# Expert numbers kept in registers between a block's two weight loads, with new merge orders

### Which function is being tuned?

```python
logits = x @ router_w.T
routing_weights, selected = sparsemixer_eval(logits, JITTER_EPS)   # top 2 of 8
dense_w = dense_w.at[tok, selected[:, 0]].add(routing_weights[:, 0])
dense_w = dense_w.at[tok, selected[:, 1]].add(routing_weights[:, 1])
for e in range(E):
    h = jax.nn.silu(x @ w_gate[e].T) * (x @ w_up[e].T)
    out = out + dense_w[:, e:e + 1] * (h @ w_down[e].T)
...
x = _layernorm(x + _L0_attn_ref(x, ...), axis=-1)
x = _layernorm(x + _L0_ffn_ref(x, ...), axis=-1)
x = _layernorm(x + _L1_attn_ref(x, ...), axis=-1)
x = _layernorm(x + _L1_ffn_ref(x, ...), axis=-1)
x = _layernorm(x + _L2_attn_ref(x, ...), axis=-1)
x = _layernorm(x + _L2_ffn_ref(x, ...), axis=-1)
x = _layernorm(x + _L3_attn_ref(x, ...), axis=-1)
x = _layernorm(x + _L3_ffn_ref(x, ...), axis=-1)
```

### What does the change do?

The first call of `expert_of` for a block reads its number and keeps the register; the second call for the same block, of the other of the two weight loads, takes the register over. The five merge strings and the bank string are replaced by others of the same length; of each the first line is shown here, and of the lines left out most differ too, in parts.

```diff
 MERGE = dict(
     PE=(
-        "0000111002000000000000100022300000000000000002003311111113111111111111111111111011000001100112100020"
...
+        "0000111000002000000000000122300000000000000303000211111111111311111111111111101110000011001110202002"
...
     DVE=(
-        "0000000111001010100122222120001203033331000110031200032002223123111313131100111301110000000001022220"
...
+        "0000000111001000110122222100020102333331000301010031200023221211323111300111301311100001000000122200"
...
     ACT=(
-        "0010000000020000000001000000003111211111111111311111110101100000102020222022222222220000100002222200"
...
+        "0010000000020000000000001000300111112111111111111310111011000002010021220222222222222020002200002000"
...
     POOL=(
-        "0001100010222331111322200002333030000000011110010000000000000221212111112111000011333311111111113120"
...
+        "0001100001222331131100002222303330000000010110100100000000000221122111112111000011111111111131332322"
...
     SP=(
-        "0000000000000000000000000000000000010100101111111011111111111111111111111112112121222222221222222222"
...
+        "0000000000000000000000000000000000000011011111011111111111111111111111111112121121222222221222222222"
...
 BANK_OF = (
-    "0000000110234134230452677140632643634133441314621624621241631432123232342164136414632432426263242663"
...
+    "0000000112340134232405677142543524517147447174571235134314353427417474714372341413503253230250345405"
...
@@ -2697,8 +2697,14 @@
             }
             h_down = packs["ffn3"][:, 2 * E8 * FF3:2 * E8 * FF3 + E8 * 384]
 
-            def expert_of(k, j):
-                return sp.value_load(block_expert[0:1, k % STREAMS, j:j + 1], min_val=0, max_val=E8 - 1)
+            named = {}
+
+            def expert_of(k, st, j):
+
+                if (k, st, j) not in named:
+                    named[k, st, j] = sp.value_load(block_expert[0:1, k, j:j + 1], min_val=0, max_val=E8 - 1)
+                    return named[k, st, j]
+                return named.pop((k, st, j))
 
             def load_gu(k, st, i):
 
@@ -2712,7 +2718,7 @@
                     sp.wait_ge(*spent(q, u, unit_of(u, GU_ITEMS[u][v][-1])))
                 m = nf * rows
                 for j in GU_ITEMS[st][i]:
-                    e = expert_of(k, j)
+                    e = expert_of(k, st, j)
                     at = (j - GU_ITEMS[st][i][0]) * 256
                     sp.dma_start(w_gu[:, n % RING_W, at:at + 2 * m].rearrange("p (g n) -> p g n", g=2),
                                  sources[st][:, 0:2, bass.ds(e * m + (128 if st == "D2" else 0), m)]).then_inc(
```

More of the change, by code:

```diff
@@ L75 @@
     PE=(
-        "0000111002000000000000100022300000000000000002003311111113111111111111111111111011000001100112100020"
-        "2220220222222222222000001222222200000222002020202203233333331111103300110333333311113313313233333303"
-        "3333310111131110000101010101100100100000030022222112211222212012222222112211221221221212111111111100"
-        "0010012202200000000002333330330000000333330030000000000001203333300300033333333223222232221111210000"
+        "0000111000002000000000000122300000000000000303000211111111111311111111111111101110000011001110202002"
@@ L80 @@
+        "2102202222222222222220220000222222000100002020202203233333331111133113333033131010103133313332333333"
+        "0333310111131111101011110010000000222220000220000122212112032112222222221120222221121111110000100111"
+        "1111020020221100000002333330033000000333330030000000000001203333300300033333333223222232221111210000"
         "0000010000000112222231000101111010101022223131311111120011111111111111301111113022222211111111111111"
-        "1133013122121221122221231233333332333300002332330222222300001222122222222222121222220003322233233222"
@@ L82 @@
[L82 to L85, removed]
+        "1101212122121122221212333333230000020233332222223333300022233223222322222211222222001301333332222222"
@@ L86 @@
+        "2222222220002233223323223333231331111131310333333112333233333333333232333331101000000333333330000303"
+        "3013013100303033030000030000022032200120200230320200003020000300021212010111111013311132211213111111"
+        "1111111111233111133133333111311121112111333212212222212222222233232222222222222222322222323222222222"
+        "2233333333333333333333333333333333333333333333333333"
     ),
     DVE=(
-        "0000000111001010100122222120001203033331000110031200032002223123111313131100111301110000000001022220"
@@ L89 @@
-        "0220010122210000002200002002220033033111130111112123330321133011330301000300111111111111030330110012"
-        "2221222221020111011122112222222222222221122112100000000000000000202000020033330133333013012222332200"
+        "0000000111001000110122222100020102333331000301010031200023221211323111300111301311100001000000122200"
+        "2200222022100001020000012002220033033111111111321203233011333011330301000300111111111111110010222202"
+        "2222323103122111221112110222220222222022211200100000000000000011020020020033303133333013012222332200"
@@ L91 @@
         "3300003000000333323333333300003302300000111111120010000100101111111001002201100001101101000002131333"
[L92 to L95, removed]
+        "1111111111112233311111211111222222233300011111111111222222222122111221111122112212113300023200030030"
@@ L96 @@
+        "0022222222222200023322322220223320333330012222222220212233333333332223222332103323322320220031311111"
+        "1333333333333013133311130333331111001132023330331333003310113033200333122021322220013222222330230320"
+        "3231122112133111222312221333331331331333313213212320233322022333233322212212013333333332332332333333"
     ),
     ACT=(
-        "0010000000020000000001000000003111211111111111311111110101100000102020222022222222220000100002222200"
-        "0000000000220223233333103301311131331311331323333330330011113111111111100010101101100100000300211221"
@@ L100 @@
-        "2222122120222222221122222222222211211111111100100102000000000220000230033330003033300300200000001333"
+        "0010000000020000000000001000300111112111111111111310111011000002010021220222222222222020002200002000"
+        "1000000000220223233333133111113013131333013333233330330011113111111111111111100100000020002222202102"
+        "2012101312222222222222222222201121111110000101100100020100011220000230033330003033300300200000001333"
         "3333300333303333333322030202200221120011000000110010022111132110001001111000002221113111112011111101"
-        "1133031111111122211221112211111113303111212222222111222112133333333000023323222232212222221202122222"
@@ L103 @@
-        "2222003322232233222332012223233233333222223333222111133303333322333333333231333333030011000333333333"
-        "3313033333212223323330000200000220100000000333201111111111132311331131111131111332222212232222022222"
-        "3222222222323313333333333333333332333333"
+        "1133031111111122211221112211111110122212222211111222112133333000022333222222333233222223322210122222"
+        "2220013332223332222232022222232333323332223332321111133033333323333332333233331333311000003333333333"
@@ L106 @@
+        "0031300003330130000232220200333003020300212111110331321111111112131133331112311133222221222232222222"
+        "3222232222201333333333333333333333233333"
     ),
     POOL=(
-        "0001100010222331111322200002333030000000011110010000000000000221212111112111000011333311111111113120"
-        "2000222220211211222222222222220000000100000000011103333313332232233333333333333111111111111111112222"
-        "23333222220222222222222333330133333033333333333300001121111223000002222313111333312222233333"
-    ),
@@ L112 @@
-    SP=(
-        "0000000000000000000000000000000000010100101111111011111111111111111111111112112121222222221222222222"
-        "2222222222222223223233333323332333333333333333333333333333300003000000000000000000011111111111111111"
+        "0001100001222331131100002222303330000000010110100100000000000221122111112111000011111111111131332322"
+        "2222322002001111220222222222220000000000000000111103333333132232233333333333333111111111111111112222"
+        "23333222220222222222222333330333330133333333333300001211111202300022223311113333012222233333"
+    ),
@@ L115 @@
+    SP=(
+        "0000000000000000000000000000000000000011011111011111111111111111111111111112121121222222221222222222"
+        "2222222222222223322233333332332333333333333333333333333333300000000000030000000000011111111111111111"
         "1111112222222222222222222222233333333333333333333333000000000000000000000000000000000001001010111111"
-        "1101111111111111111111111111112221222222222221222222222222222222222322323233333332333333333333333333"
+        "1111111011111111111111111112112122222122222222222222122222222222222322323233333332333333333333333333"
@@ L120 @@
 BANK_OF = (
-    "0000000110234134230452677140632643634133441314621624621241631432123232342164136414632432426263242663"
[L122 to L130, removed]
```

(10 more changed lines are left out.)

### What did one profiled run look like?

The page is one execution under the profiler, slowest core; times in us unless marked ns, Lnnn a source line. Parts: engine busy times, 40 slices in busy tenths (PEclk is TensorE's granted clock), DMA queues, the critical chain, the costliest instruction groups (busy, mean ns, idle before and its releaser), DMA issues.

```text
span 1222.5 us, 19615 instructions
## 1 busy us (share of the span) xinstructions
PE 950.6 (78%) x5900; PEld 659.0 (54%) x5900; DVE 761.3 (62%) x2435; ACT 612.8 (50%) x1170; POOL 402.5 (33%) x443
## 2 busy tenths in 40 slices
PE   0276587885664858888999899899999999877681
PEld 0276566674543644464544465445535588766681
DVE  6775334464474578557786686868866686574442
ACT  0023243655353526588676766466566465344340
POOL 1434441345354353314124222025200313315222
PEclk9997687887787968698979899888978899889786
DMA  7156453544313200210010311000031147547672
GB/s 288 53 176 182 148 163 108 151 141 125 96 39 100 72 18 6 86 53 18 7 31 18 87 40 54 1 1 1 12 91 37 41 134 222 147 130 223 194 222 61
DMA packets 134520, 115.51 MB, mean 94 GB/s; under 512 B 11400, under 2 KB 130192, under 8 KB 134128
## 3 DMA queue, kind: packets, MB, share of 16 engines
q1 hardware_dynamic: 124704, 95.24, 26.9%
q0 software_dynamic: 6144, 12.60, 3.5%
q10 hardware_dynamic: 3568, 6.43, 1.5%
HBM read 95.08 MB, written 21.11 MB: 95 GB/s over the span
## 4 chain that ended last, share of the span: by engine, by line
PE 52%; DVE 15%; ACT 8%; issue 6%; POOL 5%; SPq 4%; another core or an unknown queue 4%; DMA 4%; ACTq 1%; POOLq 0%; DVEq 0%
PE bank L655 10%; PE bank L973 10%; PE bank L597 7%; PE bank L701 4%; PE bank L996 4%; ACT L2090 3%; SPq L2701 2%; PE bank L604 2%; DMA x_group<-x_slots 2%; PE bank L740 2%; POOL x_slots L2561 2%; PE bank L670 2%; PE bank L586 2%; PE bank L963 1%
## 5 line engine op out<-in xcount | busy, mean ns | idle before, releaser
L655 PE MATMUL bank<-xt_group,w_gu 128*128 128x128 f32 (+1 forms) x1440 | 214.2, 301 | 37.8 <-ACT xt_group L2150 16.1
L655 PEld LDWEIGHTS bank<-xt_group,w_gu 128*128 128x128 f32 (+1 forms) x1440 | 196.8, 209 | 47.7 <-ACT xt_group L2150 18.5
L2090 ACT ACT_TABLE_LOAD x136 | 174.5, 1283 | 15.5 <-DVE negmax L1524 6.5
L973 PE MATMUL bank<-picked,w_dyn 128*128 128x512 f32 x320 | 148.0, 612 | 0.0
L701 PE MATMUL bank<-w_dn,hid 128*128 128x128 f32 (+1 forms) x720 | 115.9, 299 | 20.9 <-DVE hid L1479 9.5
L701 PEld LDWEIGHTS bank<-w_dn,hid 128*128 128x128 f32 (+1 forms) x720 | 102.7, 212 | 27.3 <-DVE hid L1479 11.4
L2531 POOL TENSOR_SCALAR rstd<-mv 128x4 f32<-128x4 f32 x32 | 6.6, 206 | 304.9 <-DVE mv L1292 304.3
L973 PEld LDWEIGHTS bank<-picked,w_dyn 128*128 128x128 f32 x320 | 60.5, 196 | 76.7 <-issue 76.7
L2644 POOL TENSOR_TENSOR att<-att,lsm 128x512 f32<-128x512 f32 x64 | 67.1, 1066 | 92.2 <-DVE lsm L1712 80.7
L1479 DVE TENSOR_TENSOR hid<-bank,hid 128x256 f32<-128x256 f32 (+1 forms) x80 | 35.3, 453 | 99.1 <-ACT hid L2130 63.7
L1475 DVE SCALAR_TENSOR_TENSOR hid<-bank,early,hid 114x128 f32<-114x128 f32 x180 | 51.5, 345 | 61.1 <-ACT hid L2128 35.3
(11 more groups left out here) (333 smaller groups left out, 1933.5 us busy)
## 6 DMA issues: line engine op xcount, KB each, us to landing
w_gu<-in_ffn SPq DMA_DIRECT2D x60, 342.0 KB
w_gu<-in_ffn SPq DMA_DIRECT2D x60, 256.0 KB
x_group<-x_slots SPq DMA_DIRECT2D x60, 192.0 KB
y_slots<-early SPq DMA_DIRECT2D x60, 192.0 KB
w_dn<-in_ffn SPq DMA_DIRECT2D x60, 192.0 KB
w_dn<-in_ffn SPq DMA_DIRECT2D x60, 128.0 KB
w_gu<-in_ffn SPq DMA_DIRECT2D x60, 128.0 KB
w_dn<-in_ffn SPq DMA_DIRECT2D x60, 64.0 KB
```

Of the source, the lines that this page charges most:

```text
L655: last = nc.tensor.matmul(bk[0:rows, o:o + 128], w_gate_up(k, st, j, half, f), xt_group[:, group_slot(k, st, g), c:c + 128], start=True, s ...
L973: last = nc.tensor.matmul(bk[:], part("dyn", "ex_w2")[:, h * 384 + at:h * 384 + at + 128], picked[:, 2 * h + t - 1, :], start=False, stop= ...
L2090: A.preload_act_table_set(name)
```

### What were the times without the change?

| | before |
|---|---|
| median of 3 runs | 1213.02 us (1211.52 to 1214.49) |
| profiled execution, its time | 1224.54 us |
| its span in the trace | 1222.5 us |
| mean granted TensorE clock | 0.855 |
| TensorE matmuls busy | 950.6 us, 78% |
| VectorE busy | 761.3 us, 62% |
| ScalarE busy | 612.8 us, 50% |
| GpSimd busy | 402.5 us, 33% |
| HBM read / written | 95.08 MB / 21.11 MB |

### Did it help?

Faster: a run takes 1.5% less time than it did.

| | before | after |
|---|---|---|
| median | 1214.97 us (1211.52 to 1219.24, 10 runs) | 1197.84 us (1188.09 to 1201.79, 10 runs) |
| ratio, 95% interval | | 0.985 (0.982 to 0.9881) |
| profiled execution, its time | 1224.54 us | 1201.16 us |
| its span | 1222.5 us | 1199.4 us |
| mean granted clock | 0.855 | 0.874 |

The kernel became 1.5% faster, 17 us.

A forecast was written before the change was run, and what follows sets the result against it. TensorE was taken to set the pace over the whole span, with the change acting on the sync queue. Reads 8 to 10 us plus order 0 to 3 us gave 1213 - 10 = 1203 us, range 1187 to 1218 us (8 in 10).

The forecast's parts named there:

- most of the saved queue time would only lengthen waits: Sync queue: 180 reads dropped save 76 us, mostly off the path, where it waits 268 us for block_expert and 122 us for TensorE.
- the queue is the limit in the second mixture stage: From 240 to 420 us, line 2701 holds 9.2% of the chain, 16.6 us, and the queue's own issues another 9%.
- The term for the reads, 8 to 10 us: Sync queue, line 2701: half of its 25.7 us in the chain is 12.9 us, cut to 8 to 10 us gained.
- a discount: Cut from 12.9 to 8 to 10 us, since with a shorter queue the chain jumps to a transfer or TensorE.
- the new strings add 0 to 3 us: New order of steps and banks, fitted to a shorter queue: 0 to 3 us more gain, with no size from the rows.
- a new order may bring a new stall of about 15 us, and end at 1219 us: In-order engines stand at a step whose input isn't ready, like the 15.1 us at 1121.7 us; slower by over 0.2%: 0.20.

### Why was the prediction right in its direction, and short on the gain?

The main cause of the outcome is the one named: the sync queue, which issues the mixture stages' weight loads, spent time on the path reading each block's expert number twice. With the registers kept and the old strings the kernel took 1198.17 us against 1215.24 us, ratio 0.9867 (0.9825 to 0.9909), at the same granted clock; the full change took 1197.84 us against 1214.97 us, ratio 0.985 (0.982 to 0.9881). The new strings alone gave 0.9914 (0.9885 to 0.9942), and with them the same queue holds 2% of the chain in place of 4 and 6%, so of the full change's 17 us the registers hold 8 us if they come second and 16 us if they come first. The forecast was 1203 us with 1187 to 1218 us as the range.

- **That most of the saved queue time would only lengthen waits.** It held. With the registers kept and the old strings, the queue's own time fell by 105.6 us, its waits grew by 90.9 us (640.6 to 731.5 us), and 14.7 us came off the span, beside a second profile of before. The wait for VectorE's expert numbers hardly moved, 268.2 us before and 273.6 us after; the waits for buffers and for results to store took up the rest.
- **That the queue is the limit in the second mixture stage.** It held for the strings of before, and is the best shown of the steps: from the first shared matmul of that stage to the first matmul of the dynamic stage, the kernels that read that stage's numbers twice took 259.3 to 260.5 us and those that read them once 249.6 to 250.3 us. Under the new strings it doesn't hold: the stretch is 237.2 us with both reads and 237.8 us with one, and the queue has 0.5 us of the chain from 240 to 420 us even with both.
- **The term for the reads, 8 to 10 us.** This is the term that was mis-sized, with the strings added after it as the prediction did: it measured 16 us (0.0133 x 1215, interval 11 to 21). (On top of the new strings it measured about 8 us, 0.985 / 0.9914.) It was taken as half of the 25.7 us that the read's own line held in the chain of waits that ended last, less a discount. A read also brings an assertion and the gaps around it, 0.57 us in the queue in place of the 0.42 us of its two main instructions. And the issues behind a read come late too, while the chain books that under other lines: the sequencer as a whole held 4% and 6% of the chain in the two profiles of before, 49 and 73 us, not 2.1% and 25.7 us. It fell to 2% with the registers kept. Beside these the half needed something added, and the discount took something off.
- **That the new strings add 0 to 3 us.** On top of the kept registers it held, about 2 us (0.985 / 0.9867), too small to tell from nothing. But they are more than that: alone, with both reads made, they gave 0.9914 (0.9885 to 0.9942), about 10 us. They too keep queue time off the path (from 240 to 420 us the sequencer's pieces fell from 33.1 to 0.5 us), so the halves are in good part substitutes. The prediction had the new order fitted to a shorter queue; by the point values it helped the long one more.
- **That a new order may bring a new stall of about 15 us, and end at 1219 us.** Such waits did grow: work with no named releaser went from 4.0% to 5.9% of the chain, 49 to 71 us, with one of 14.4 us near 118 us. It didn't decide the sign. Most of it was there in the kernel with the new strings alone too (5.6%), and less in that with the registers alone (3.4%, with one of 10.8 us near 118 us), so the growth seems to belong to the strings.

The same line share misled a second time, when each of the 360 reads was made once more, 720 in all: 20 to 40 us were expected from 25.7 us for 360 reads, and 104.7 us came (ratio 1.0851). The share of the chain prices neither a removal, where half of it was 12.9 us and 16 us came back, nor an addition, where the queue turns last at places at which it had slack.

On the price of a register load, the Trainium skill, page "DMA: Bandwidth & Descriptors", section "Latency and other measured facts", gives about 600 ns as the floor of a `tensor_load`. This case's trace doesn't agree for the instruction itself, whose median is 269 ns, and that decides; the whole read, load, register operation, assertion and gaps, spaces the issues by 0.53 to 0.57 us.

What stays open: how the gain outside the second stage splits between the first and the last, since keeping the registers in the last stage alone gave 0.9964 (0.9928 to 0.9999) and in the second alone 0.9957 (0.9923 to 0.9991), and the first was not tried alone. How the strings gain is open too. The granted TensorE clock rose with the new strings (0.869 with them alone, 0.874 with both halves, 0.855 and 0.865 in the profiles of before, 0.865 with the registers alone). With the strings alone the kernel took 1204.35 to 1208.93 us at 0.869 to 0.874, about what the kernel before took in its runs at 0.869 and 0.871 (1212.89 and 1207.1 us), so all or most of the strings' gain goes with the clock; no run separates cause from effect there. And no run separates a read's work from the mere number of instructions in the queue, as every run that changed the number of reads changed both.

### What carries over to other kernels?

On a queue that issues many small dynamic transfers, count the register instructions between two issues and measure the distance from issue to issue; that distance, not the duration of one instruction, is the price. Keep a value read once in a register as long as it is needed. Before adding up gains of a shorter queue and of a better order, try each alone: if both work on the same wait, the second brings less. Here the new strings left the kept registers nothing to gain in the second mixture stage. And take a second profile of the kernel before when the first lies off its median: here it moved a milestone by 9 us with no edit.

### What did the runs show of the hardware?

In some stretches the sync sequencer moves in steps of about 0.70 us, whichever instruction is at hand. Pieces of the chain of the kernel before (second profile), without the pieces of 0.02 us and less between them; the second fence is its timeline of GpSimd in the same stretch:

```profile
293.85 0.70 SPq L2701
294.57 0.69 SPq L2701
295.28 0.69 SPq L2736
296.01 0.69 issue
296.71 0.69 issue
297.42 0.70 issue
298.14 0.69 SPq L2736
```
```profile
294.03 0.95 POOL L2574 DMA_INDIRECT nx<-y_slots,pos  x1 [0.30 <-issue]
295.28 0.95 POOL L2574 DMA_INDIRECT xt<-y_slots,pos  x1 [0.31 <-issue]
296.53 0.95 POOL L2574 DMA_INDIRECT nx<-y_slots,pos  x1 [0.30 <-issue]
297.78 0.94 POOL L2574 DMA_INDIRECT xt<-y_slots,pos  x1 [0.30 <-issue]
```

A register operation of 0.15 us elsewhere takes 0.69 us at 294.57 us, and the read from 293.85 us to the transfer's first instruction at 295.28 us costs 1.43 us where it costs 0.57 us elsewhere. Such stretches are in the kernel with the registers kept as well (278 to 283 and 287 to 298 us), so the change doesn't end them. TensorE shows a like one in after, from the timeline near 120 us, again while GpSimd issues indirect DMAs:

```profile
120.84 0.27 PE L655 MATMUL bank<-xt_group,w_gu 128*128 128x128 f32 x1 [1.21 <-issue]
120.94 0.97 POOL L2561 DMA_INDIRECT x_slots<-x,pos  x1 [0.31 <-issue]
...
122.24 0.27 PE L655 MATMUL bank<-xt_group,w_gu 128*128 128x128 f32 x1 [1.13 <-issue]
```

Matmuls of 0.27 us start 1.40 us apart. In both stretches GpSimd was issuing a run of indirect DMAs, one every 1.25 us. That they are the cause is not shown: no kernel here took these away, and they are not enough by themselves. With the registers kept and the old strings GpSimd issued them every 1.26 us from 273.0 us on, and at 276.3 and 277.5 us the sequencer still took 0.28 and 0.27 us for a load and 0.15 us for a register operation.
